# Local attention: the mask enters the score banks through ScalarE, and two small steps change place

## What was changed

The mask is no longer written by PE in each unit. ACT copies it from `MASKB` into banks 4 and 5, in one instruction of 128 x 1024 elements (`mask(u)`), after `exp(u-1)`; it first waits until `shift(u-1)` has read the banks. The score matmuls all have `start=False` and accumulate onto it. Once in a layer, ahead of its first projection, PE runs two bf16 matmuls of 128 rows and 512 columns over banks 4 and 5 with `start=True` ("primed"). PE's gate waits for `s.masked` in place of `s.shifted`. In ACT's list `square(n+1, i, 1)` moves ahead of the two `turned_probs`. The guard on the sums goes from DVE to POOL, as a `tensor_scalar` with a constant behind `pair(n+1, i, 1)` (and behind the pairs at a layer's start), and the tile `TINY` goes. A square now waits for `s.sums` where it waited for `s.sums_guarded`. The first row of the mask table now holds the kind of both windows of a tile.

```diff
-    mask = np.stack([np.tile(np.concatenate([v, own], 1), (1, 4)) for v in (none, before)], 1).astype(f)
+    first = np.where(np.arange(P)[:, None] < WIN, none, before)
+    mask = np.stack([np.tile(np.concatenate([v, own], 1), (1, 4)) for v in (first, before)], 1).astype(f)
...
-            dve.memset(TINY[:, :, :], 1e-24).then_inc(s.tiny, 1)
...
                             def gate():
-                                if u:
-                                    pe.wait_ge(s.shifted, HALVES * layer + u)
-                                else:
+                                pe.wait_ge(s.masked, HALVES * layer + u + 1)
+                                if u == 0:
                                     pe.wait_ge(s.cleared, 2 * layer + 2)
                                 pe.wait_ge(s.turned, ready_turn(u, 1) + 1)
...
                         def scores(u):
                             n, i = divmod(u, 2)
-                            for r in range(2):
-                                for w in range(2):
-                                    kind = 0 if n % NT == 0 and w == 0 else 1
-                                    pe.matmul(PS[w * WIN:(w + 1) * WIN, 4 + r, :], k.identb[r * HD:(r + 1) * HD, r * HD:(r + 1) * HD],
-                                              MASKB[r * HD:(r + 1) * HD, kind, :], start=True, stop=False)
...
-                                                       start=False, stop=t == 3)
+                                                       start=False, stop=t == 3, skip_group_check=True)
...
+                        for r in range(2):
+                            mm = pe.matmul(PS[:, 4 + r, :], k.identb[:, :], MASKB[:, 0, :], start=True, stop=True)
+                        mm.then_inc(s.primed, 1)
                         pe.wait_ge(s.weights, 96 * layer + 96)
...
                         def square(n, i, x):
...
-                                act.wait_ge(s.sums_guarded, HALVES * layer + 2 * (n - 1) + i + 1)
+                                act.wait_ge(s.sums, HALVES * layer + 2 * (n - 1) + i + 1)
...
+                        def mask(u):
+                            if u:
+                                act.wait_ge(s.shifted, HALVES * layer + u)
+                            else:
+                                act.wait_ge(s.primed, layer + 1)
+                            kind = 0 if u // 2 % NT == 0 else 1
+                            act.activation(PS[:, 4:6, :], MASKB[:, kind, :].unsqueeze(1).to_broadcast([P, 2, G]), ACT.Copy).then_inc(s.masked, 1)
+
                         nc.scalar.preload_act_table_set(LNEXP)
+                        mask(0)
...
                             if u:
                                 exp(u - 1)
+                                mask(u)
+                            if more:
+                                square(n + 1, i, 1)
                             if u >= 2:
                                 turned_probs(u - 2, 0)
                                 turned_probs(u - 2, 1)
-                            if more:
-                                square(n + 1, i, 1)
...
                         def sums(n, i):
...
-                            dve.wait_ge(s.sums, HALVES * layer + 2 * n + i + 1)
-                            dve.tensor_tensor(SS[:, i, :, :], SS[:, i, :, :], TINY[:, :, :], ALU.max).then_inc(s.sums_guarded, 1)
...
+                        def guard(n, i):
+                            pool.wait_ge(s.sums, HALVES * layer + 2 * n + i + 1)
+                            pool.tensor_scalar(SS[:, i, :, :], SS[:, i, :, :], 1e-24, None, ALU.max).then_inc(s.sums_guarded, 1)
...
                         for i in range(2):
                             for x in range(2):
                                 pair(0, i, x)
+                            guard(0, i)
                             for x in range(2):
                                 scale(0, i, x)
...
                             if n < TILES - 1:
                                 pair(n + 1, i, 1)
+                                guard(n + 1, i)
```

More of the change, by code:

```diff
@@ L1568, in stage_local_transformer @@
     (
-        s.mask_loaded, s.tiny, s.weights, s.tables, s.tables_made, s.layer_vectors, s.wo_loaded, s.ffn_loaded, s.cleared,
+        s.mask_loaded, s.weights, s.tables, s.tables_made, s.layer_vectors, s.wo_loaded, s.ffn_loaded, s.cleared,
         s.projected, s.squared, s.rotated, s.paired, s.sums, s.sums_guarded, s.logs, s.norms, s.ready,
@@ L1573, in stage_local_transformer @@
         s.wo_in_psum, s.x1, s.gate_in_psum, s.a_in_psum, s.gelu, s.h, s.y_in_psum, s.x2, s.mean_in_psum, s.xsum, s.centred, s.fsquared, s.sqsum,
-        s.var_in_psum, s.log_var, s.rstd, s.xnormed, s.affine, s.rest
+        s.var_in_psum, s.log_var, s.rstd, s.xnormed, s.affine, s.rest, s.primed, s.masked
     ) = (sem("loc_" + n) for n in (
-        "mask_loaded", "tiny", "weights", "tables", "tables_made", "layer_vectors", "wo_loaded", "ffn_loaded", "cleared",
+        "mask_loaded", "weights", "tables", "tables_made", "layer_vectors", "wo_loaded", "ffn_loaded", "cleared",
         "projected", "squared", "rotated", "paired", "sums", "sums_guarded", "logs", "norms", "ready",
@@ L1580, in stage_local_transformer @@
         "wo_in_psum", "x1", "gate_in_psum", "a_in_psum", "gelu", "h", "y_in_psum", "x2", "mean_in_psum", "xsum", "centred", "fsquared", "sqsum",
-        "var_in_psum", "log_var", "rstd", "xnormed", "affine", "rest"
+        "var_in_psum", "log_var", "rstd", "xnormed", "affine", "rest", "primed", "masked"
     ))
@@ L1600, in stage_local_transformer @@
         WO = sb("locwo", [P, CH, D])
-        TINY = sb("loctiny", [P, 2, 8])
         W = sb("locw", [P, KD, WC])
@@ L1968, in _ @@
                         dve.wait_ge(s.tables_made, layer + 1)
-                        dve.wait_ge(s.tiny, 1)
                         for i in range(2):
```

## The computation

```
DIM, DEPTH, HEADS, DIM_HEAD, WINDOW = 256, 6, 16, 64, 64
def local_attention(q, k, v):              # q, k, v: (b, 16 heads, n, 64)
    nw = n // 64                           # windows of 64 queries
    bk2, bv2 = (look(bk), look(bv))        # keys, values of the window before and of its own: 128
    mask = (it < jb) | (it > jb + w) | (jb == -1)
    sim = einsum('bhwie,bhwje->bhwij', bq, bk2) * 8.0
    sim = where(mask, -finfo.max, sim)
    attn = softmax(sim, -1)
    return einsum('bhwij,bhwje->bhwie', attn, bv2)
def attn_layer(x, Wqkv, qs, ksc, Wo):
    q, k, v = split(x @ Wqkv, 3, -1)
    q = l2norm(q) * qs;  k = l2norm(k) * ksc   # l2norm: t / max(norm(t), 1e-12)
    q = q*cos*scale + rotate_half(q)*sin*scale
    k = k*cos/scale + rotate_half(k)*sin/scale
    return local_attention(q, k, v) @ Wo
for i in range(6):
    x = attn_layer(shift_tokens(x), Wqkv[i], q_scale[i], k_scale[i], Wo[i]) + x
    x = ffn_layer(shift_tokens(x), ...) + x
```

## Baseline

| | |
|---|---|
| median of 3 executions | 4206.19 us |
| the profiled execution | 4203.48 us |
| its span, first to last instruction | 4201.6 us |
| busy: PE, DVE, ACT, POOL | 91%, 59%, 45%, 39% |
| mean granted PE clock | 0.961 of full speed |
| attention blocks in the span | six, each about 340 us; the first from 859.3 to 1199.9 us |

### Profiler output for the unedited kernel

The page is one execution under the profiler, slowest core; times in us unless marked ns, Lnnn a source line. Parts: engine busy times, 40 slices in busy tenths (PEclk is TensorE's granted clock), DMA queues, the critical chain, the costliest instruction groups (busy, mean ns, idle before and its releaser), DMA issues. The chain is left out here.

```text
span 4201.6 us, 68839 instructions
## 1 busy us (share of the span) xinstructions
PE 3815.5 (91%) x26876; PEld 2095.3 (50%) x26887; DVE 2480.0 (59%) x3451; ACT 1901.5 (45%) x3526; POOL 1636.1 (39%) x1428
## 2 busy tenths in 40 slices
PE   6768976889999999999999999999999999998755
PEld 4433433546644565446654566446654466545422
DVE  4564545578822886258842788238862588424533
ACT  3554543556632664336633465326643366324411
POOL 0520321066710775137730576116741377300045
PEclk9989987999999999999999999999999999999877
DMA  4000000021110111101120111101101011100396
GB/s 150 1 20 23 0 1 11 21 76 32 31 62 13 28 29 23 62 22 29 29 74 0 33 29 31 62 16 28 29 20 62 23 31 29 50 0 11 107 278 192
DMA packets 95681, 185.74 MB, mean 44 GB/s; under 512 B 14089, under 2 KB 46593, under 8 KB 94337
## 3 DMA queue, kind: packets, MB, share of 16 engines
q1 hardware_dynamic: 87152, 169.28, 13.7%
q0 software_dynamic: 6144, 9.44, 1.2%
q10 hardware_dynamic: 2064, 2.62, 0.2%
HBM read 112.45 MB, written 20.09 MB: 32 GB/s over the span
## 5 line engine op out<-in xcount | busy, mean ns | idle before, releaser
L1713 PE MATMUL PS<-locw,X 128*128 128x512 f32 x2304 | 1058.1, 596 | 30.0 <-PEq L133 13.2
L1996 POOL TENSOR_TENSOR locm<-locm 128x512 f32<-128x512 f32 x384 | 488.4, 1272 | 546.5 <-DVE locm L1930 546.0
L1713 PEld LDWEIGHTS PS<-locw,X 128*128 128x128 f32 x2304 | 408.4, 191 | 428.5 <-issue 353.3
L2002 POOL TENSOR_TENSOR locm<-locm,locrn 128x512 f32<-128x512 f32 x384 | 392.4, 1043 | 434.5 <-ACT locrn L1837 434.5
L2115 PE MATMUL PS<-locxn,locw 128*128 128x512 f32 x960 | 428.2, 604 | 19.9 <-DVE loch L2238 19.9
L2009 POOL TENSOR_TENSOR locpr<-locpr,locrs 128x512 f32<-128x512 f32 x384 | 391.0, 1039 | 132.3 <-DVE locrs L1959 116.3
L1871 ACT ACTIVATE locva<-PS 128x512 f32<-128x512 f32 x192 | 114.7, 597 | 623.1 <-PE PS L1772 563.3
L1928 DVE TENSOR_TENSOR locm<-PS,loctab 128x512 f32<-128x512 f32 x384 | 265.3, 691 | 191.0 <-ACT locsq L1827 191.0
L2238 DVE SCALAR_TENSOR_TENSOR loch<-PS,locvec,locgl 128x512 f32<-128x512 f32 x144 | 106.8, 749 | 354.8 <-PE PS L2115 265.2
L2115 PEld LDWEIGHTS PS<-locxn,locw 128*128 128x128 f32 x960 | 183.3, 193 | 262.0 <-issue 232.2
L1930 DVE TENSOR_TENSOR locm<-PS,loctab 128x512 f32<-128x512 f32 x384 | 261.1, 680 | 0.0
(11 more groups left out here) (330 smaller groups left out, 6415.8 us busy)
## 6 DMA issues: line engine op xcount, KB each, us to landing
locve<-locva SPq DMA_DIRECT2D x372, 128.0 KB, 2.3
locw<-in_L2f_wqkv SPq DMA_DIRECT2D x36, 512.0 KB, 9.5
BIG<-in_L3f_gu SPq DMA_DIRECT2D x16, 768.0 KB, 9.7
moe_sums<-none SPq DMA_DIRECT2D x2, 4352.0 KB, 23.0
locw<-in_L2f_w SPq DMA_DIRECT2D x6, 1386.0 KB
BIG<-moe_sums SPq DMA_DIRECT2D x16, 512.0 KB, 9.6
moewp<-in_L3f_gu SPq DMA_DIRECT2D x10, 768.0 KB, 15.8
loctab<-in_L2f_tabs SPq DMA_DIRECT2D x6, 1024.0 KB, 12.2
```

Source lines behind the costliest of these rows:

```text
L1713: mm = pe.matmul(PS[:, o % 2, :], k.X[:, j, at - j:at - j + P], W[:, j, col:col + G], start=j == 0, stop=j == KD - 1)
L1996: pool.tensor_tensor(M1[:, j, :], M1[:, j, :], M2[:, x, :], ALU.add).then_inc(s.paired, 1)
L2002: pool.tensor_tensor(heads(M1[:, j, :]), heads(M1[:, j, :]), RN[:, i, x, :].unsqueeze(2).to_broadcast([P, 8, HD]), ALU.mult).then_inc(s.re ...
```

## A guess before measuring

PE was taken to bound the attention stage. From 4203.5 us, 36.5 + 2.3 - 1.5 - 2.6 = 34.7 us saved gives 4168.8, plus 2.7 to the median of runs 4171.5 us; range 4158 to 4188.

## Timing with the edit

New time over old: 0.9924, so faster.

| | kernel before | kernel after |
|---|---|---|
| median of 5 executions each, same chip | 4206.38 us (4205.8 to 4214.39) | 4178.64 us (4171.28 to 4188.33) |
| ratio, 95% interval | | 0.9924 (0.9907 to 0.9941) |
| profiled execution, its span | 4203.48 us, 4201.6 | 4188.33 us, 4186.5 |
| mean granted PE clock | 0.961 | 0.957 |

The account below looks back on a forecast made before the run.

Parts of the forecast that it names:

- main case: Whole kernel: masks off PE shorten steady units to 9.16 us, 4171.5 us in all; own range 4158 to 4179, chance 0.72.
- masks off PE: Steady unit on PE: dropping four mask matmuls saves 0.19 us in each of 192 units, 36.5 us (34.6 to 46.1).
- third unit's wait for DVE: Third unit of a layer: without the guard on DVE, PE's load no longer waits 0.39 us; 2.3 us gained.
- priming and guard at the start: Layer start: two priming matmuls lose 2.6 us in all, the guard on POOL, 0.25 later, loses 1.5 us.
- The bound of 0.18: First score group: without masks ahead it may be 0.06 us slower, leaving 0.18 of the masks' 0.24 saved.
- Rival 1: Score weights' load comes into the open: only 0.11 us a unit saved, 4186.9 us; chance 0.12.
- The passage: PE's switch from 128-row to 64-row matmuls: costs 0.95 us with masks as with fp32 tiles.
- The gate: PE's wait for the mask in project's loads: ACT's mask comes 0.28 us ahead, no cost up to 1.33 duration.
- Rival 2: Mask late at PE's gate: ACT's write above 1.33 us; at 1.6, 4223 us; chance 0.05 slower, 0.03 part lost.
- ACT's load: Steady unit: ACT's work rises by 0.95 us to about 7.6 of 9.2 us.
- Rival 3: PE's chain through ACT and DVE is a ring without the scores: units stay 9.35, about 4206 us; chance 0.05.
- The order on ACT: ACT's list: square of k moved ahead of two probability copies runs at the same time; copies have 1.0 us to spare.

Follow-up runs that it names:

- mask_plus512: The kernel after, with ACT writing one bank (512 columns) of the mask once more ahead of the mask write and waiting for it; 4185.45 us, ratio 0.9937.
- mask_twice: The kernel after, with ACT writing all 1024 mask elements twice for each unit but a layer's first, the second write waiting; 4254.98 us, ratio 1.0093.
- guard_dve: The kernel after, with the guard on the sums back on DVE with its tile of constants; 4177.79 us, ratio 0.9911.

## Review

### Why the prediction was right

The forecast was 4171.5 us; the two measurements of the kernel are 4178.64 and 4169.51 us. The main case held, unit by unit. That the forecast is within 2 us of one of them and 7 of the other is more than its terms can claim, since the two differ by 9. Per block that starts at full clock:

| term | predicted | measured | from |
|---|---|---|---|
| masks off PE, 32 units | -6.08 (0.19 each) | -5.76 (0.180 each) | units of 9.347 and 9.167 |
| third unit's wait for DVE | -0.39 | -0.06 | 8.32 to 8.09, less 0.18 |
| priming and guard at the start | +0.68 | +0.50 | 18.35 and 18.85 |
| sum | -5.79 | -5.32 | blocks: 339.01 - 333.69 = 5.32 |
| times six | -34.7 | -31.9 | |

- **Masks off PE.** Right in mechanism and size. The bound of 0.18, worked out from `attend`'s entry, was the value; the 0.01 added to it was not there. Rival 1 is out: beyond the 0.06 already charged, nothing of a load's length came into the open (unit 9.17, not 9.24). The passage stayed at 0.95. The Trainium skill, "TensorE: Matmul & The Clock Gate", Part 3, lets a weight load overlap only matmuls of another row group. This trace agrees in part. The 0.76 idle ahead of the first score load fits, and that price was in the kernel before as well, so the rule costs this change nothing. But the ordinary 128-row loads do overlap 128-row matmuls: loads and matmuls are both 0.43 apart, and a load runs for 0.19 of it. The row group alone doesn't decide it here.
- **The gate.** The mask took 1.02 us against 1.05 assumed and is there 0.31 ahead of the gate, 0.28 forecast. The Trainium skill, "ScalarE: Activation LUTs", step by step, says a write to PSUM has the lower latency; 1.02 against the 1.05 of the exponent, which writes SBUF, is in that direction, but the two differ in function and data type as well, so it is no test. Rival 2 was further off than I wrote: PE's load may be 0.32 later without cost, so in a steady unit the price begins at about 1.02 + 0.31 + 0.32 = 1.65 us of mask and not at 1.33. mask_plus512 and mask_twice show the two sides. ACT's load was overstated: it is busy for about 6.2 us of a unit (208.98 of 310 us), not 7.6; nothing in the sum rested on it.
- **Rival 3, a ring of its own through ACT and DVE.** Out. The unit fell in full, and ACT's idle time before `value` fell from 3.47 to 2.32: the ring ran through the masks, as argued, and the load behind DVE's product still has 0.25. The premise of this rival, that this chain has "no slack", was the misreading of the next point: a load may be 0.32 late before PE loses anything.
- **The third unit.** This step failed, in size: 2.3 us predicted, 0.4 measured. "PE's load at 893.90 had 0.63 idle (0.24 is ordinary)" read the weight-load line as if PE's matmuls had waited 0.39. On the matmul lines before had no such gap; they lost 0.06 to 0.07.
- **The start.** 0.68 predicted, 0.50 measured, but not by my list: I gave 0.43 to the priming, 0.25 to the guard and nothing to `mask(0)`, which was to run in the 2.43 us in which ACT idled before its first square. "At a layer's start PE is at 1.2 GHz" was read from the second layer alone; in before the last four layers start at 2.4 GHz, and there ACT idles only 0.75 between its table load and that square, less than the mask's 1.03:

```profile
1839.87 1.28 ACT L1879 ACT_TABLE_LOAD   x1 [20.48 <-PEq L2052]
1841.90 0.60 ACT L1827 ACTIVATE locsq<-PS 128x512 f32<-128x512 f32 x1 [0.75 <-PE PS L1713]
```

  The guard is 0.15. The rest, 0.35, is shared by priming and mask, which are late together, so that neither has a price of its own. That this is near the 0.43 charged to the priming is luck: its working was for the half clock.
- **The order on ACT** I counted as needed and free; it is free and not needed.
- **The whole run.** The terms I left out are larger than those I argued about: 15.3 us in unchanged code in one execution, and medians of the same kernel 9 us apart. The range of 4158 to 4188 held both, for reasons that it was not made from. No run leaves the priming out, so that it is needed at all is not shown.

### What to carry to other kernels

Read the wait of a weight load and that of its matmul separately: a load may be late, and name an engine as the cause, while the matmuls run without a gap; only what the matmul lines or the period of the loop show is lost time. Price an instruction taken from the bounding engine by the distance between its neighbours' starts, and take off what the neighbour needs once it stands alone. And before an experiment on one of several things added at the same place, ask which others are as late: taking them away one by one can show nothing for each, though together they cost.

### What the runs showed of the hardware

- PE tolerates a weight load 0.32 us late, behind 512-column fp32 matmuls at full clock, at no cost (mask_plus512). A load 0.39 late cost 0.07 (before, third unit), one 0.56 late 0.24 (guard_dve) and one 0.75 late 0.43 (mask_twice): the lateness less 0.32.
- Four bf16 matmuls of 64 rows and 512 columns, one for each quadrant, cost 0.214 us together, though each has a duration of 0.40.
- ACT writes 128 x 1024 bf16 values as fp32 into PSUM in 1.02 us, and PE, which writes banks 0 and 1 meanwhile, is not slowed: the unit is 9.167 with the write and without it.
- After two `start=True` matmuls over banks 4 and 5 at a layer's start, the `start=False` products of 32 units in a row added onto what ACT had written there, 0 or -1e30, with no mask from PE in between (after).
- DVE's maximum of two tiles in SBUF, 128 x 16 elements, takes 0.17 us where it starts 0.12 to 0.14 ahead of the end of a POOL instruction on 128 x 512 elements, and up to 0.97 where it starts earlier; in all 192 cases of guard_dve it ends 0.03 to 0.05 behind that end. The same maximum with a constant takes POOL 0.25. The Trainium skill, "SBUF — State Buffer", "Who interferes with whom", says that a DVE instruction with two SBUF inputs contends with a POOL instruction that reads SBUF, and that the port pair which they share is an exclusive lock; the ends in this trace agree.
- The unchanged code outside the attention differs from execution to execution by some 15 us with the granted clock (0.89 against 0.73 in the same 30 us), and a feed-forward block takes between 148.0 and 151.1 us, within one execution as well. What makes the clock fall later or earlier there stays open.
